# Reordered front, and the values of group 1 by seven products

### Which function is being tuned?

```python
output = x @ weight                       # (128, 64, 512)
q = x @ wq
k = x @ wk
alpha = q @ k^T                           # per batch, (64, 64)
alpha = maximum(alpha, 0) * (adj != 0)
alpha = softmax(alpha, axis=1)            # over the rows n
x = layernorm(x + alpha @ output)         # eps 1e-5, no weights
```

### What was edited?

- Front: the x tiles have a semaphore each. Tile 2 is loaded behind the first half of weight, on both issuing engines. The value tile of x tile 0 is made among the first units, ahead of M, and wq is turned in two halves between these units. Group 1's x is turned on VectorE ahead of the split of M, and converted on ScalarE ahead of group 0's z. Two of the sixteen idle products at the start are left out. The logits of group 0 go chunk by chunk instead of tile by tile.
- SyncE: the load of group 2's turned x and adjacency is issued ahead of the wait for the sums of weight.
- FANCY goes from 2 to 1: the v of group 1 is made by seven products in the general step, and the special third step is gone. On VectorE group 2's x is turned in the step of group 1, behind group 0's softmax. On GpSimd the step of group 1 splits two blocks of z (z11 and z22) ahead of the low parts of group 2's x; the low parts and sums t follow.

```diff
-        FANCY = 2
...
-        FIRST_UNITS = ((1, 0), (1, 1), (2, 0), (2, 1), (3, 0), (3, 1), (1, 2), (2, 2), (3, 2), (1, 3), (2, 3), (3, 3))
-        TURN_WQ_AFTER = (3, 2)
+        FIRST_UNITS = ((1, 0), (1, 1), (2, 0), (2, 1), (3, 0), (3, 1), (1, 2), (2, 2), (3, 2), (0, 0), (0, 1),
+                       (0, 2), (1, 3), (2, 3), (3, 3), (0, 3))
...
+            load_tile(queue, quadrants, 1)
             load_w(queue, quadrants, 0)
+            load_tile(queue, quadrants, 2)
         def turned_wq(j):
...
             load_front(sp, (0, 1))
-            load_tiles(sp, range(C), 2, 3, x_tiles23_loaded)
+            load_tile(sp, range(C), 3)
             load_w(sp, range(C), 1)
             load_quads(wk_quads[:, 0:C], wk_cols[0], wk_loaded[0])
-            load_tiles(sp, range(C), 0, 0, x_tile0_loaded)
+            load_tile(sp, range(C), 0)
...
             load_turned(1)
+            load_turned(2)
+            load_adj(2)
             sp.wait_ge(w_sums_low, 4)
             load_rows(1)
-            load_turned(2)
-            load_adj(2)
             for g in range(1, G):
                 if g + 2 < G:
...
+            def first_logits():
+                pe.wait_ge(m_kept, H)
+                for c in range(C):
+                    pe.wait_ge(first_z_low, c + 1)
+                    for r in range(R):
+                        rows = slice(r * P, (r + 1) * P)
+                        nc.tensor.matmul(raw_logits[:, r], zT[:, c, HIGH, rows], xT[:, 0, c, :, rows],
+                                         start=(c == 0 and r % H == 0), stop=False, skip_group_check=True)
+                        mm = nc.tensor.matmul(raw_logits[:, r, HIGH], zT[:, c, LOW, rows], xT[:, 0, c, HIGH, rows],
+                                              start=False, stop=(c == C - 1), skip_group_check=True)
+                mm.then_inc(logits_ready, 1)
+            def logits_of(g, slot, tiles=range(R)):
...
             pe.wait_ge(blocks_cleared, 1)
-            idle_products(16)
+            idle_products(14)
             for r, c in FIRST_UNITS:
...
-                if (r, c) == TURN_WQ_AFTER:
+                if (r, c) in TURN_WQ_AFTER:
                     pe.wait_ge(identity_ready, 2)
-                    for j in range(C):
+                    for j in TURN_WQ_AFTER[r, c]:
                         turn_wq(j)
...
             def first_step():
+                pe.wait_ge(v_low, R)
                 for i in range(C):
-                    if i > 0:
-                        pe.wait_ge(v_low, i)
                     for c in range(C):
                         if i == 0:
                             pe.wait_ge(m_low, c + 1)
                         mm = split_product(product[i][:], lambda c, s: first_left(c, i, s),
                                            lambda c, s: xT[:, 0, c, s, :], chunks=[c])
                     mm.then_inc(first_z_ready, 1)
-                pe.wait_ge(first_z_low, 1)
-                v_tile(0, 0, FIRST_V_BANK)
-                logits_of(0, 0, first=True)
-            def step(g, half, slot, first=False, second=False, third=False, last=False):
+                first_logits()
...
+                v_product(g, slot, 1)
+                pe.wait_ge(residual_added, R * g)
+                v_product(g, slot, 5)
+                pe.wait_ge(v_kept, 3 * (g - FANCY) + 1)
+                v_product(g, slot, 6)
+                logits_of(g, slot, tiles=(0, 1))
+                pe.wait_ge(v_kept, 3 * (g - FANCY) + 2)
+                v_product(g, slot, 7)
+                logits_of(g, slot, tiles=(2, 3))
+                v_product(g, slot, 2)
+                pe.wait_ge(v_added, 3 * (g - FANCY) + 1)
+                v_product(g, slot, 3)
+                pe.wait_ge(v_kept, 3 * (g - FANCY) + 3)
+                v_product(g, slot, 4)
...
             w_part(3)
-            for n in range(3):
-                w_sum_part(n)
+            tile_part(0, 3)
+            w_sum_part(0)
+            w_sum_part(1)
             wq_part(0)
             wk_part(0)
-            for j in range(1, C):
-                wq_part(j)
+            wq_part(1)
+            w_sum_part(2)
+            wq_part(2)
+            wq_part(3)
             v_part(0, FIRST_TILES[0], 0)
             w_sum_part(3)
             wk_part(1)
-            v_part(0, FIRST_TILES[1], 1)
-            v_part(0, FIRST_TILES[2], 2)
+            for n in range(1, R):
+                v_part(0, FIRST_TILES[n], n)
             wk_part(2)
             wk_part(3)
-            tile_part(0, 3)
             for j in range(H):
                 m_part(j)
                 keep_m(j)
             for j in range(H, C):
...
                 if first:
-                    m_sums_part(0)
-                    first_z_part(0)
-                    m_sums_part(1)
-                    first_z_part(1)
-                    first_z_part(2)
                     turn_part(0)
                     turn_part(1)
-                    first_z_part(3)
-                    v_part(g, FIRST_TILES[3], 3)
+                    first_z_part(0)
+                    m_sums_part(0)
+                    m_sums_part(1)
+                    for i in range(1, C):
+                        first_z_part(i)
                     t_parts(T_ORDER[0:2])
                     keep(g + 1, 0, 1)
-                    t_parts(T_ORDER[2:3])
+                    t_parts(T_ORDER[2:4])
                 else:
                     act.wait_ge(logits_ready, g)
-                    if second or third:
+                    if second:
                         act.wait_ge(v_ready, R * g)
+                        keep(g, 2, 7)
+                        turn_part(0)
+                        added_part(g, 0, 0, 0)
+                        turn_part(1)
+                        added_part(g, 1, 1, 1)
+                        z21_part(g)
+                        added_part(g, 2, 0, 1)
...
-            turn_tile(1, x_tile1_loaded)
+            def turn_half(g, h, first=False):
+                dve.wait_ge(x_quads_loaded, 16 * C * (g + 1))
+                if first:
+                    dve.wait_ge(tile_low, R)
+                else:
+                    dve.wait_ge(t_added, 4 * g)
...
+            turn_tile(1)
             tile_part(1, 0)
             w_part(0)
             w_part(1)
-            turn_tile(2, x_tiles23_loaded)
-            turn_tile(3, x_tiles23_loaded)
+            turn_tile(2)
+            turn_tile(3)
             tile_part(2, 1)
             tile_part(3, 2)
             turn_wk(0)
-            turn_tile(0, x_tile0_loaded)
+            turn_tile(0)
+            tile_part(0, 3)
             add_w()
             wq_part(0)
             wk_part(0)
...
             wk_part(3)
-            tile_part(0, 3)
+            turn_half(0, 0, True)
+            turn_half(0, 1, True)
+            v_part(0, FIRST_TILES[3], 3)
             for j in range(C - 1):
                 m_part(j)
             w_sum_part(0)
             w_sum_part(1)
...
             def first_step():
                 for k in range(H):
                     add_m(k)
-                for k in range(H):
-                    m_sums_part(k)
-                turn_half(0, 0, True)
                 first_z_part(0)
-                turn_half(0, 1, True)
+                m_sums_part(0)
                 for i in range(1, C - 1):
                     first_z_part(i)
                 w_sum_part(2)
                 first_z_part(C - 1)
                 turn_links(0, 0, 0)
-                w_sum_part(3)
-                v_part(0, FIRST_TILES[3], 3)
+                m_sums_part(1)
                 fold_and_mask(0)
                 subtract_max(0)
                 softmax(0, True)
...
+            def step(g, half, slot, second=False, turns=True, last=False):
+                if second:
+                    turn_half(1, 0)
+                    add_up(g, 0, 2, 0)
                 else:
                     rest(g, half, slot)
                 dve.wait_ge(x_loaded[1 - slot], 16 * (half + slot))
                 add_residual(g - 1, 1 - slot, 0)
                 add_up(g, 1, 5, 2)
                 add_residual(g - 1, 1 - slot, 1)
+                if second:
+                    turn_half(1, 1)
+                    turn_links(g, half, slot)
                 take_stats(g - 1, 1 - slot, 0)
                 z21_part(g)
                 for r in (2, 3):
@@ -1190,6 +1125,8 @@
                 aggregate(range(R))
                 if last:
                     return
+                if second:
+                    w_sum_part(3)
                 if turns:
                     turn_half(g + 1, 0)
                     turn_half(g + 1, 1)
...
-                if second:
-                    added_part(g, 0, 1, 0, 0)
-                    turn_low(halves_before(g + 1), 0, 1 - slot)
-                    added_part(g, 1, 2, 1, 1)
-                    turn_low(halves_before(g + 1) + 1, 1, 1 - slot)
+                if first:
+                    pool.wait_ge(m_added, 4 * H)
+                    turn_lows()
```

(87 more changed lines are left out.)

28 lines of the change are left out of this document (8 added, 20 removed).

### What did one profiled run look like?

One profiled execution on the slowest core, in us unless ns is written; L12 is line 12 of the kernel. 1 busy time (PEld: TensorE's weight loads), 2 busy tenths in 40 slices (PEclk: granted clock), 3 DMA queues, 4 the chain that ended last, 5 costly groups with the idle time before them and its releaser, 6 DMA issues.

```text
span 460.2 us, 9293 instructions
## 1 busy us (share of the span) xinstructions
PE 449.6 (98%) x3343; PEld 429.3 (93%) x3343; DVE 336.9 (73%) x618; ACT 263.1 (57%) x443; POOL 327.2 (71%) x292
## 2 busy tenths in 40 slices
PE   7999999999999999999999999999999999999994
PEld 5788998999999999999999999999999999999983
DVE  4889798767768677676877677677667767765676
ACT  4645444766573746657374756648375664837352
POOL 1203979788879697787959778796977878797213
PEclk9999999999999999999999999999999999999998
DMA  8943341586270736427082633608173450502204
GB/s 203 249 119 78 107 90 27 144 220 209 49 230 10 189 100 147 139 61 218 6 213 72 177 108 76 205 5 240 44 182 103 89 195 1 180 4 93 91 1 183
DMA packets 72806, 55.88 MB, mean 121 GB/s; under 512 B 20560, under 2 KB 55376, under 8 KB 72784
## 3 DMA queue, kind: packets, MB, share of 16 engines
q1 hardware_dynamic: 72336, 55.20, 43.6%
q10 hardware_dynamic: 448, 0.39, 0.3%
HBM read 38.80 MB, written 16.78 MB: 121 GB/s over the span
## 4 chain that ended last, share of the span: by engine, by line
PE 92%; POOL 3%; SPq 2%; DMA 1%; DVE 0%; ACT 0%; issue 0%; POOLq 0%; DVEq 0%
PE product L366 60%; PE attended L366 9%; PE attended L456 9%; PE raw_logits L419 9%; PE raw_logits L421 3%; DMA x_sb<-in_L_gnn_wq 1%; PE raw_logits L366 1%; POOL xT L1259 1%; SPq L249 1%; POOL t_raw L1306 1%; SPq L253 1%; SPq L286 0%; PE attended L439 0%; POOL t_split L1310 0%; PE attended L464 0%
## 5 line engine op out<-in xcount | busy, mean ns | idle before, releaser
L1259 POOL TENSOR_TENSOR xT<-halfT,xT 128x1024 fp32r<-128x1024 f32 x30 | 72.1, 2430 | 62.1 <-ACT xT L602 62.1
L366 PE MATMUL product<-w_split,xT 128*128 128x256 f32 (+1 forms) x624 | 98.1, 307 | 1.2 <-DVE xT L865 1.2
L1310 POOL TENSOR_TENSOR t_split<-t_raw,t_split 128x512 fp32r<-128x512 f32 x60 | 77.2, 1299 | 29.1 <-ACT t_split L660 29.1
L366 PEld LDWEIGHTS product<-w_split,xT 128*128 128x128 f32 x624 | 86.1, 190 | 6.9 <-DVE xT L865 1.6
L366 PE MATMUL product<-t_split,m_split 128*128 128x256 f32 x720 | 91.2, 283 | 0.5 <-POOL t_split L1310 0.5
L366 PEld LDWEIGHTS product<-t_split,m_split 128*128 128x128 f32 x720 | 89.4, 192 | 1.9 <-issue 0.6
L366 PE MATMUL product<-xT,m_split 128*128 128x256 f32 (+1 forms) x588 | 80.7, 292 | 0.0
L366 PEld LDWEIGHTS product<-xT,m_split 128*128 128x128 f32 x588 | 76.9, 191 | 3.2
L981 DVE TENSOR_TENSOR x_sb<-attended,x_sb 128x512 f32<-128x512 f32 x60 | 39.7, 683 | 34.2 <-PE attended L456 34.0
L419 PE MATMUL raw_logits<-xT,zT 128*128 128x256 f32 x256 | 61.0, 329 | 0.0
L421 PE MATMUL raw_logits<-xT,zT 128*128 128x128 f32 x256 | 57.0, 223 | 0.0
(11 more groups left out here) (106 smaller groups left out, 722.7 us busy)
## 6 DMA issues: line engine op xcount, KB each, us to landing
x_sb<-in_x SPq DMA_DIRECT2D x16, 1024.0 KB, 5.0
x_quads<-in_x SPq DMA_DIRECT2D x60, 256.0 KB, 4.5
out<-x_sb SPq DMA_DIRECT2D x15, 1024.0 KB, 4.5
adj_sb<-in_adj SPq DMA_DIRECT2D x128, 16.0 KB, 1.8
t_raw<-in_L_gnn_wk SPq DMA_DIRECT2D x16, 64.0 KB, 3.7
x_sb<-in_L_gnn_wq SPq DMA_DIRECT2D x2, 512.0 KB, 5.7
out<-x_sb SPq DMA_DIRECT2D x4, 256.0 KB, 2.0
x_sb<-in_L_gnn_weight SPq DMA_DIRECT2D x6, 128.0 KB, 4.0
```

The lines of the kernel that those rows point to most:

```text
L366: mm = nc.tensor.matmul(bank, stationary(c, s), moving(c, t), start=(starts and c == 0 and s == t), stop=(c == last and s == LOW), skip_gr ...
L1259: nc.gpsimd.tensor_tensor(xT[:, slot, h * H:(h + 1) * H, LOW, :], halfT[:, h], xT[:, slot, h * H:(h + 1) * H, HIGH, :].bitcast(F32), ALU.s ...
L1310: nc.gpsimd.tensor_tensor(t_split[:, i, :, LOW, :], t_raw[:, i], t_split[:, i, :, HIGH, :].bitcast(F32), ALU.subtract).then_inc(t_low, 1)
```

### How long did it take before?

| | before |
|---|---|
| time, median of 3 (us) | 461.99 (461.84 to 462.00) |
| the profiled execution's own time / its span (us) | 462.2 / 460.2 |
| TensorE matmul busy | 449.6 us, 98% |
| VectorE / ScalarE / GpSimd busy | 336.9 / 263.1 / 327.2 us |
| mean granted clock of TensorE | 0.996 of full speed |
| span from 5.0 to 48.8 us: TensorE busy of 43.8 | 41.88 us |
| step of group 1, 48.8 to 77.2: TensorE busy of 28.4 | 27.93 us |
| step of group 2, 77.2 to 103.8: TensorE busy of 26.6 | 26.60 us |
| step of group 3, 103.8 to 130.4: TensorE busy of 26.6 | 26.60 us |
| waits of TensorE from 0 to 110 us | 1.8 blocks cleared, 1.2 xT (VectorE), 0.7 wq (DMA), 0.5 t_split (GpSimd) |
| one transpose of half a group on VectorE, 128x1024 | 1224 ns |
| one high part of half a group on ScalarE, 128x1024 | 1049 ns |
| one low part of half a group on GpSimd, 128x1024 | 2430 ns |
| one GpSimd operation of 128x512 | 1.30 us |

### What was predicted before the run?

TensorE was taken to bound the kernel. Group 1's step, at 33.5 us, would take 5.1 us more; less 0.6 in the front, 462.0 + 4.5 = 466.5 us, between 463.6 and 468.3.

### Did it help?

The kernel now needs 1.2% more time.

| | before | after |
|---|---|---|
| time, median (us) | 462.0 (461.84 to 462.17) | 467.7 (467.45 to 468.58) |
| span of the profiled execution (us) | 460.2 | 465.7 |
| group 1's step begins (us) | 48.80 | 47.43 |
| step of group 1 (us) | 28.40 | 35.24 |
| step of group 2 (us) | 26.60 | 26.60 |

The ratio of the times is 1.0123, with a 95% interval of 1.0111 to 1.0135: the kernel became slower by 1.2%. The steps begin where TensorE starts the first product of the group's z; for after this is 47.43 and 82.67 in place of 48.80 and 77.20.

The account below looks back on a forecast made before the run.

Parts of the forecast that it names:

- The late chain: Group 1's step: operations from group 0's softmax to VectorE's addition put the third v product at 30.5 us, not 23.7.
- the way over scale and shift: Group 1's step: GpSimd's sums, scale and shift, two normalisations, ScalarE's copy and VectorE's addition precede the third v product.
- The length of the step: Group 1's step: TensorE loses nearly 7 us, so the step takes 33.5 us, 5.1 more than before.
- The front: Ahead of group 1's step: the unit of tile 0 fills the wait for wq, a gain of 0.6 us.
- The wait for t_split: Group 1's step: GpSimd starts group 1's sums earlier, which should take away this 0.5 us wait.
- The 0.9 us of v by seven products: Group 1's step: forty-eight 512-column products (11.0 us) become seven of 1.44 us (10.1 us), a gain of 0.9 us.
- the 460.0 us: Group 1's step, other side: addition ends before the third product, only gains count, 2 us; chance of faster 0.11.
- Later groups: Steps after group 1's: their chain starts early enough to settle again, at 26.6 us.

### Why was the prediction right, and where its sizes were off?

The main cause of the measured loss of 5.7 us: with v of group 1 made in the general step, the third product of v must wait until VectorE has added up, and this addition hangs on GpSimd's sums t for group 2, once by way of scale, shift, normalisation and a copy on ScalarE, and once by way of VectorE's own queue. In this one step that work begins late, behind group 0's softmax: GpSimd takes up the low parts of group 2's x 15.7 us into the step, where it takes up the next group's 6.2 us into a settled step. TensorE stood still for 3.95 us there, and then ran two products at a lower clock for 1.6 us more. With the four sums cut to 8 of 256 columns and every order kept, the kernel took 462.31 us (1.0001 of the kernel before) instead of 467.7 us (1.0123).

Step by step:

- **The late chain.** The prediction added up the operations from the end of group 0's softmax to the end of VectorE's addition and put the third product at 30.5 us into the step. It started at 30.77, and the chain of waits in the changed kernel goes through exactly these operations. The softmax ended 8.0 us into the step; then VectorE took 4.8 us, ScalarE 1.7, GpSimd 13.4 (13.1 had been counted), and the normalisations, the copy and the addition 2.8.
- **One chain named, two there.** The prediction named only the way over scale and shift. Shortening only that way gave nothing (ratio 1.0136, against 1.0123), since VectorE turns group 3's x ahead of the addition and for this waits for the fourth sum. The sum over the one way came out right because in the changed kernel it is the later of the two: VectorE has turned group 3's x 1.5 us before it can begin the addition. Shortening it put the fourth sum 1.8 us later, and so the other way took its place.
- **The length of the step.** The prediction said 33.5 us; it was 35.24. The term that was missing is the clock: the granted clock over the two products behind the wait was 0.58 and 0.66, and they took 4.47 us instead of 2.88. From 78.80 to 81.80 it read 0.50, half of full speed. With useless products in the gap they took 2.96 us and the kernel 466.4 us. The Trainium skill, "TensorE: Matmul & The Clock Gate", section "What's actually happening", says that an idle TensorE falls to 1.2 GHz, half of 2.4, and returns under load; the rows agree, with 0.50 behind the wait of 3.95 us and 1.00 again from 82.67 on.
- **The front.** Predicted 0.6 us, measured 1.37 us in the trace and 0.27% (1.2 us) with the front alone. The traces of the seven kernels with this front begin group 1's step between 47.26 and 48.32, so one trace gives this gain only to about 1 us. Mis-sized was the gain of turning wq in two halves between other products: before, the transposes and their wait took from 15.59 to 18.43, 2.84 us; after, they took 0.87 us twice. That is 1.1 us, of which the wait for wq, the only part that was counted, is 0.65. Where the rest of the gain comes from isn't shown.
- **The wait for t_split.** It was to go and stayed (0.56 us after, 0.47 before). GpSimd began the low parts of group 1's x at 37.4 instead of 41.4, but they took 5.7 us instead of 5.2, and it now makes all four sums (43.11 to 49.65) ahead of the first split. That split began at 49.65 instead of 50.92, 1.3 us earlier, and the step itself began 1.4 us earlier. This wait cost nothing more, since the one for the long chain came behind it.
- **The 0.9 us of v by seven products.** TensorE does less, but the general step has a wait that the plain one lacks: the fifth product of v waits 1.3 us for the residuals. The prediction put a group 1 step without the long wait at 26.6 us, though its own two gains take only 1.4 us off 28.4, which gives 27.0. With the sums cut short and no long wait left the step took 29.53 us, where the plain one behind the same front took 28.54, and the kernel took as long as before (ratio 1.0001). So the 460.0 us that the prediction held out if the chain were early enough were not there to be had in this order of queues, and the step lost rather than won by the seven products. In the changed kernel this miss is hidden, as the third product waits for the chain in any case.
- **Later groups.** They were to settle at 26.6 us at once, and did: the steps of groups 2 and 3 took 26.60 us each.

The span grew by 5.5 us, 1.0 more than the 4.5 that were forecast: 1.6 us of clock and 0.3 us of a chain that was a little longer were missing, the front gave 0.8 us more than was counted, and rounding makes up the rest. The two errors of size, clock and front, lie on opposite sides and partly cancel; so far the nearness of 466.5 to 467.7 us is luck. Between the medians the growth is 5.7 us.

The two other orders that were tried each gave back only 1.8 us of the loss. With scale and shift and the addition put ahead of what had held them, the third product did not wait, but group 2's step grew to 30.15 us (466.35 us in all). With the chain begun ahead of the softmax's end, the attention waited 4.3 us (466.37 us). Whether the addition and the sums could both be brought forward in another order wasn't tried. One candidate stands in the trace: the change put the split of z22 ahead of both low parts on GpSimd. GpSimd then stood idle for 2.2 us before z22, though the first half of x was ready for it at 57.78. The kernel before made one low part between z11 and z22, and its low parts ended 19.3 us into the step, where those of the changed kernel end 20.5 us into it. How much of the 5.7 us this order costs isn't shown.

### What carries over to other kernels?

A general step that has 0.3 us of slack in the middle of the kernel may have none in the first round, where the work of the engines around it has no round before to begin in: before the steady step is used one group earlier, add up its longest chain from the point where its first operation can start in that round. An operation that waits in an engine's queue holds back all behind it, so look for every queue that the late result passes through; shortening one of two parallel chains may show nothing, and a reordering that shortens one can lengthen the other. And count behind each longer wait of TensorE what its next products cost at the lower clock.

### What did the runs show of the hardware?

- TensorE stood still for 3.95 us and had then a granted clock of 0.58 over 2.43 us and 0.66 over 2.04 us, and 1.00 in the 2.83 us behind that. In slices of 0.6 us it read 0.82 from 78.20, 0.50 from 78.80 to 81.80. In the run with the early transposes TensorE stood still for 4.32 us, and the two groups of products behind that had a granted clock of 0.54 over 2.53 us and 0.72 over 1.91 us. With products in the gap it stayed at 1.00.
- VectorE's subtraction of a block, with both inputs in SBUF, took 423 ns when GpSimd was idle (the second one in the kernels before and after). It took 1187 and 1199 ns where GpSimd's own operation ran at its start (the first one), and 2031 and 2452 ns in the kernel in which it fell into GpSimd's low parts of x. The subtraction for the sums of M, 1.22 us before with GpSimd idle, took 3.05 and 1.72 us after, with GpSimd at work. The Trainium skill, "GPSIMD Engine Reference", section "1. Specifications", says that GpSimd shares its SBUF interfaces with VectorE, with contention for VectorE instructions that have two SBUF inputs; the trace agrees. A subtraction with one input in PSUM kept its time: the one at 40.82 in the changed kernel took 0.68 us, while GpSimd was busy from 37.41 to 43.15.
- In these rows a held subtraction ended just after GpSimd's operation did. The subtractions of 1187 and 1199 ns ended 0.3 us behind it, in the kernel before (56.23 and 55.95) and in the changed one (54.97 and 54.68). Those of 2031 and 2452 ns ended 0.3 us after GpSimd's two low parts did (57.96 and 57.68, 60.44 and 60.16). The DMA share was 0.00 over both subtractions of 1.2 us, so the DMA did not slow them.
